# Low half of v's second bank formed one step earlier on the vector engine, in a gated pair-weighted attention layer

### What is the reference?

```python
zn = layer_norm(z, gamma_z, beta_z)
w = softmax(einsum('bqkz,zh->bhqk', zn, w_z) + b_z + INF * (mask - 1))
mn = layer_norm(group_norm(x), gamma_m, beta_m)       # x: (1, 512, 384, 64)
v = (mn @ w_v + b_v).reshape(B, S, N, 8, 32)
o = einsum('bhqk,bskhc->bsqhc', w, v)
g = sigmoid(mn @ w_g + b_g)
out = x + (o * g).reshape(B, S, N, 256) @ w_o + b_o
```

### Which lines change?

The call for piece 1 of v's low half moves from the even step (behind the gate multiplication, ahead of line 899) to the end of the odd step before it, right behind piece 0. It is the same piece: `(c + 8) // 2` of an even step equals `(c + 9) // 2` of the odd step before.

```diff
@@ DVE, step(it, c)
                     variance_out()
-                if c % 2 == 0 and exists(it, c, 8):
-                    v_lo((c + 8) // 2, 1)
                 if exists(it, c, 0):
                     wait(dve, ghi_sb, it, PERIOD, c + 1)
                     dve.tensor_tensor(gt[:, c % 2, 1, :, :], ps_o[c % 2], gt[:, c % 2, 0, :, :],
@@
                 if c % 2:
                     if exists(it, c, 9):
                         v_lo((c + 9) // 2, 0)
+                        v_lo((c + 9) // 2, 1)
                 else:
                     if exists(it, c, 8):
                         v_lo((c + 8) // 2, 2)
```

### Where does the old version spend its time?

The page is one execution under the profiler, slowest core; times in us unless marked ns, Lnnn a source line. Parts: engine busy times, 40 slices in busy tenths (PEclk is TensorE's granted clock), DMA queues, the critical chain, the costliest instruction groups (busy, mean ns, idle before and its releaser), DMA issues.

```text
span 3209.7 us, 129097 instructions
## 1 busy us (share of the span) xinstructions
PE 2998.8 (93%) x54842; PEld 1975.0 (62%) x54842; DVE 2194.8 (68%) x3477; ACT 1908.8 (59%) x3120; POOL 1730.3 (54%) x624
## 2 busy tenths in 40 slices
PE   6776738999999999999999999999999999999998
PEld 4554525666666666666666666666666666666665
DVE  6988975666666666666666666666666666666665
ACT  4555535666666666666666666666666666666664
POOL 4666655555555555555555555555555555555530
PEclk9888858999999999999999999999999999999999
DMA  7876811111222221211222221121122222121111
GB/s 319 355 286 280 343 47 41 55 55 55 62 61 62 61 61 52 62 52 53 61 61 61 61 61 55 59 61 52 52 61 62 61 61 61 52 61 52 52 42 42
DMA packets 213479, 285.30 MB, mean 89 GB/s; under 512 B 5366, under 2 KB 202104, under 8 KB 202248
## 3 DMA queue, kind: packets, MB, share of 16 engines
q1 hardware_dynamic: 211776, 276.84, 25.2%
q0 software_dynamic: 192, 0.59, 0.1%
q10 hardware_dynamic: 1032, 0.21, 0.0%
HBM read 227.29 MB, written 50.33 MB: 86 GB/s over the span
## 4 chain that ended last, share of the span: by engine, by line
PE 89%; DVE 5%; issue 2%; POOL 2%; ACT 1%; DMA 1%; DVEq 0%; ACTq 0%; POOLq 0%; SPq 0%
PE pair L1007 48%; PE pair L1020 7%; PE pair L1032 5%; PE pair L1033 5%; PE pair L1021 5%; PE pair L1042 4%; PE pair L958 4%; PE pair L1055 3%; PE pair L1057 3%; PE pair L1056 3%; DVE reg_a L813 2%; PE pair L972 1%; DVE reg_o L784 1%; PE pair L965 1%; DVE reg_g L749 0%
## 5 line engine op out<-in xcount | busy, mean ns | idle before, releaser
L1007 PE MATMUL pair<-wth,reg_v 128*32 128x384 f16 x24576 | 1597.8, 327 | 2.1 <-issue 2.1
L602 ACT ACTIVATE reg_g<-pair,wback 128x384 f32<-128x384 f32 x1024 | 598.2, 584 | 991.5 <-PE pair L1021 991.4
L1007 PE MATMUL pair<-reg_w,reg_v 128*32 128x384 f16 x12288 | 1047.7, 326 | 9.8 <-issue 9.6
L881 DVE SCALAR_TENSOR_TENSOR pair<-pair,reg_g 128x768 f32<-128x768 f32 x512 | 494.9, 967 | 719.1 <-PE pair L1007 719.1
L1007 PEld LDWEIGHTS pair<-wth,reg_v 128*32 128x32 f16 x24576 | 661.6, 97 | 392.9 <-issue 59.6
L899 DVE TENSOR_TENSOR reg_g<-pair,reg_g 128x768 f16<-128x768 f32 x512 | 489.2, 955 | 195.3 <-ACT reg_g L626 195.3
L491 POOL TENSOR_TENSOR reg_x<-reg_x 128x1512 f16<-128x1512 f32 x64 | 196.6, 3072 | 685.1 <-ACT reg_x L579 685.1
L875 DVE TENSOR_TENSOR reg_v<-pair,reg_v 128x512 f16<-128x512 f32 x768 | 522.0, 680 | 12.4 <-ACT reg_v L610 12.4
L610 ACT ACTIVATE reg_v<-pair 128x512 f16<-128x512 f32 x768 | 458.4, 597 | 9.0 <-PE pair L1033 8.9
L626 ACT ACTIVATE reg_g<-pair 128x768 f16<-128x768 f32 x512 | 415.3, 811 | 53.0 <-DVE pair L881 11.2
L1007 PEld LDWEIGHTS pair<-reg_w,reg_v 128*32 128x32 f16 x12288 | 335.0, 97 | 161.3 <-issue 20.9
(11 more groups left out here) (136 smaller groups left out, 4073.9 us busy)
## 6 DMA issues: line engine op xcount, KB each, us to landing
reg_v<-in_x SPq DMA_DIRECT2D x12, 4096.0 KB, 12.1
reg_x<-in_x SPq DMA_DIRECT2D x64, 768.0 KB, 4.8
reg_o<-in_x SPq DMA_DIRECT2D x64, 768.0 KB, 4.8
out<-reg_o SPq DMA_DIRECT2D x64, 768.0 KB, 4.1
reg_x<-in_L_conv_z SPq DMA_DIRECT2D x36, 1024.0 KB, 10.9
reg_z<-in_L_conv_z SPq DMA_DIRECT2D x36, 1024.0 KB, 11.7
mk<-in_L_conv_mask POOLq DMA_DIRECT2D x3, 192.0 KB, 3.1
reg_w<-in_L_conv_w_v ACTq DMA_DIRECT2D x1, 64.0 KB
```

What stands on the lines that cost most here:

```text
L602: act.activation(gate[:, s % 2, a, :], ps_g[:, 0:N], ACT.Sigmoid, scale=wback[:, 1:2]).then_inc(g_sb, 1)
L881: dve.scalar_tensor_tensor(ps_o[c % 2], ps_o[c % 2], 1.0 / W_SCALE, gate[:, c % 2, :, :], ALU.mult, ALU.mult).then_inc(gated_sb, 1)
L1007: last = mm(ps_o[c % 2][32 * j:32 * j + 32, a, :], v[:, b, T * s + k, h * HC:(h + 1) * HC], w[:, k, h, :], start=k == 0 and n == 0, stop=k ...
```

### How fast was the old version?

| | before |
|---|---|
| median of 3 runs | 3210.35 us (3209.58 to 3211.82) |
| profiled execution, its own time | 3211.53 us |
| its span | 3209.7 us |
| PE busy | 2998.8 us (93%) |
| PEld busy | 1975.0 us (62%) |
| DVE busy | 2194.8 us (68%) |
| ACT busy | 1908.8 us (59%) |
| POOL busy | 1730.3 us (54%) |
| PE's share of the chain that ended last | 89% |
| PE busy, 2000 to 2500 us, granted clock 1.00 | 496.51 of 500 us |

### What was predicted before the run?

The prediction took PE to bound the 512 rows and only the turn's wait on DVE's subtraction to go: 249 x 0.20 = 50 us off 3210, giving 3161 us, with a range of 3151 to 3182 us.

### Faster or slower?

The kernel now needs 1.6% less time.

The changed kernel takes 3160.26 us (median of 4 runs, 3158.85 to 3161.83) against 3211.09 us for the kernel before (median of 4); the ratio is 0.9841, 95% interval 0.9824 to 0.9858. That is 51 us less.

A forecast was written before the change was run, and what follows sets the result against it.

The forecast's parts named there:

- PE bounds the rows: 512 rows: the chain of waits lies on PE nearly throughout; busy 496.51 of 500 us at granted clock 1.00.
- The size of the wait: Turn of x behind piece 1's subtraction, even step: PE loses 0.20 us per pair of rows, not 0.42; 249 turns.
- The moved operation fits behind the odd step: DVE, odd step: even with a layer-norm reduction, 0.91 us idle before the next gate multiplication; the moved operation takes 0.68.
- strongest way to a slower kernel: Odd steps with a reduction: 0.03 us margin used up, output products wait, about 3240 us; held unlikely, chance of slower 0.02.
- Nothing else moves on the path: DVE's line 899 waited for ACT's copy anyway and stays where it is; no further time was added or taken off.
- the little that might have stayed: A possible remainder as waits elsewhere or as PE's switch to the transposes; no row shows it apart, no size given.

### Why was the prediction right?

The prediction was 3161 us and the kernel takes 3160.26 us, 51 us (1.6%) less than before.

The main cause of the outcome: the last job of PE in an even step, six transposes of the next x, no longer waits for DVE's subtraction, which read the PSUM bank that the transposes write. By source, this wait ended the idle time of PE's weight loads 249 times before and 2 times after; the start of the transposes behind the gate matmul went from 0.36 to 0.16 us. 249 x 0.20 = 50 us of the 51. That it is this wait and nothing else in the new order was shown on the chip: with the transposes moved behind the first 12 matmuls of the next row's averages, so that they do not wait for the subtraction under either order, the kernels with the subtraction in its old and in its new place took 3219.85 and 3217.53 us, within 0.1% of each other (both near the 3216.3 us of the kernel before on that chip, as the move adds two switches of PE between full and 32-column matmuls for each pair of rows, 252 x 0.21 = 53 us); and with the new order kept but another wait of 0.45 us put ahead of the transposes, the kernel took 3283.4 us on the same chip: all of the gain given back, and more.

Point by point:

- PE bounds the rows. It held: after the change PE is busy for 497.74 of 500 us in mid-kernel at a granted clock of 1.00, and the 0.45 us of wait added ahead of each group of transposes passed into the end (252 x 0.45 = 113 of 117 us). The busy time itself hardly showed the wait: it was 496.51 of 500 us before, as the record of the matmul ahead of the transposes lasts 0.33 us and so covers most of the 0.36 us to the next start.
- The size of the wait, 0.20 us and not the 0.42 us that stand beside the weight loads. The prediction took what PE itself loses, by the starts of matmuls. It held, and is the step that made the number right: at 0.42 us the sum would have been 105 us. The idle time of the weight loads counts from the last load, and a load runs ahead of its matmul. With the wait gone the transposes' own loads do so too; timeline of the weight loads after the change:

```profile
2008.70 0.10 PEld L1020 LDWEIGHTS pair<-reg_a,wvg_lo 128*128 128x128 f16 x1
2008.86 0.48 PEld L1041 LDWEIGHTS pair<-ident_h,reg_x 128*128 128x128 f16 x6
```

  The first load of the transposes starts at 2008.86, 0.16 us ahead of its matmul at 2009.02. The Trainium skill says in "TensorE: Matmul & The Clock Gate", section "Architectural detail: the array is 16× 32×32, not 1× 128×128", that PE's queue can pull weight loads ahead of matmuls still in flight; by that rule, the trace agrees. What a wait costs PE is read from the starts of matmuls on both sides, against a pair of starts without a wait.
- The moved operation fits behind the odd step. It held, and with more room than was reckoned. The prediction's strongest way to a slower kernel started from a margin: DVE's 0.91 us of idle time ahead of the gate multiplication behind an odd step with a layer-norm reduction, less 0.68 us for the moved operation and 0.20 us for PE's earlier arrival, leaves 0.03 us. Two of these terms were wrong; the trace after shows 0.31 us. A second subtraction adds 0.60 us and not 0.68, since two back to back take 1.28 us. And the 0.20 us that PE saves lies behind the even step's multiplication: from odd to even multiplication it is 5.19 us as before (2022.99 to 2028.18 after, 2011.09 to 2016.28 before), and 5.09 us from even to odd. So 0.91 - 0.60 = 0.31. The slower outcome that hung on it did not come. Its price of 3240 us did not follow from its own terms either: 128 rows at 0.5 us are 64 us, which gives 3274 us with nothing gained and 3225 us with the whole gain.
- Nothing else moves on the path. It held; DVE's waits shifted and shrank with the kernel's time (its idle time ahead of the gate multiplication fell from 719.1 to 517.2 us, that ahead of the low half of the gated result rose from 195.3 to 343.0). Of the little that might have stayed as the cost of switching PE to the transposes nothing shows: they start 0.16 us behind the gate matmul, the distance that was reckoned with.

Moving the same subtraction later instead, behind the low half of the gated result, cost far more than the wait it made: 3860.01 us, where the wait of 1.84 us more in each pair of rows accounts for 464 of the 645 us. The trace ties the rest to the clock: behind 106 of 242 standstills of about 2 us it fell to half speed, and the 72 averages took 4.72 in place of 3.04 us (107 falls in all, 107 x 1.68 = 180 us). The studied change has no part in that: at its place the clock is 1.00 before and after.

### What carries over to other kernels?

Where the bounding engine reuses a bank, look at which operation frees it, and put that operation at the first place in its own engine's order where its input is ready and the engine is idle; here 0.68 us of DVE work moved into an idle stretch took 0.20 us off PE for each pair of rows. Size such a wait by the distance between the starts on the bounding engine with and without it, not by the idle time of its weight loads. And to see whether a reordering worked through one wait, take that wait away with both orders: if the difference between them vanishes, it was the wait.

### What did the runs show of the hardware?

A wait can cost more than its length. With standstills of 0.45 us in each pair of rows (one more wait put ahead of the transposes) the granted clock stayed at 1.00 from 1000 to 3000 us. With standstills of about 2 us (the subtraction put behind the low half of the gated result) it fell to 0.50 (1.2 GHz) for 3.4 us, 107 times in 242 pairs, and a group of 72 matmuls then took 4.72 in place of 3.04 us. In 106 of the 107 the clock fell between 0 and 1.5 us after PE had resumed, so the price is paid by the work behind the standstill. The Trainium skill ("TensorE: Matmul & The Clock Gate", "What's actually happening") says that a clock gate passes half or all of the pulses, 1.2 or 2.4 GHz, by how busy PE has been recently; by that rule, the trace agrees with its two levels, as 0.50 and 1.00 are the only values in its record of the clock. Why one pair fell and the next did not was not tested.

Switching PE between full matmuls and matmuls in 32-column tiles costs about 0.1 us: with the six transposes put among the averages, the averages started 0.26 us behind a full matmul and the transposes 0.27 us behind the averages, where 0.16 us is the distance within one kind. These two added switches, 252 x 0.21 = 53 us, took back what the missing wait had given.
